# An audio tower on one core: sixteen weight folds laid out over the 32 tiles of the front stage

### Which function is being tuned?

```python
# x: (256, 256, 207), adj: (207, 207), w1: (16, 64), w2: (64, 16), wp: (16 * 207, 512)
xg = x.reshape(b, p, s2, f).transpose(0, 1, 3, 2)
h = gelu(einsum('nm,bpmd->bpnd', adj, xg) @ w1)
g = einsum('bpnd->bpmd', adj, h) @ w2     # sums adj over its other axis, per node
out = g.reshape(b, p, f * s2) @ wp        # tokens x 512
...                                       # attention, then experts
```

### What does the change do?

The folds are laid out differently over the tiles. Tiles 0 to 3 do one whole fold each (folds 0 to 3), tiles 4 to 27 do half a fold each: the tiles of a quad do fold 2·quad + 2 half 0, its half 1, then the next fold's half 0 and half 1. Tiles 28 to 31 do none. The waits are counted by halves, `wp` is loaded and its slot reused once in two tiles from tile 4 on, and each engine's loops now run over quads 1 to 6 with folds, with quad 0 and quad 7 outside.

```diff
-    FOLD_QUADS = PATCH // XS
+    FOLD_QUADS = 1 + 2 * (PATCH - XS) // XS
...
+        def folds_of(quad, s):
+            if isinstance(quad, int) and quad == 0:
+                return [(s, 0), (s, 1)]
+            return [(2 * quad + 2 + s // 2, s % 2)]
+        def fold_slot(quad, s):
+            return s % 2 if isinstance(quad, int) and quad == 0 else s // 2
+        def fold_uses(quad, s):
+            return s // 2 if isinstance(quad, int) and quad == 0 else quad + 1
+        def halves_before(quad, s):
+            return 2 * s if isinstance(quad, int) and quad == 0 else XS * quad + s + XS
...
# SyncE, per tile
-                        if with_fold:
-                            sp.wait_ge(fold_done, 2 * (XS * quad + s) + 2)
-                            load_wp(XS * quad + s + 2, s % 2)
+                        i, j = folds_of(quad, s)[-1]
+                        if with_fold and j == 1:
+                            sp.wait_ge(fold_done, 2 * i + 2)
+                            load_wp(i + 2, fold_slot(quad, s))
...
# GpSimd's queue, per tile
-                            store_fold(t, s % 2)
+                            for i, j in folds_of(quad, s):
+                                store_fold(i, j, fold_slot(quad, s))
...
# TensorE
-                def fold(i, s, uses):
+                def fold(j, s, uses):
+                    n0, nn = NODE_SPLIT[j]
                     pe.wait_ge(wp_loaded[s], 32 * uses + 32)
-                    for j, (n0, nn) in enumerate(NODE_SPLIT):
-                        for c in range(WINDOWS):
...
-                            if with_fold or (s == 0 and fold_before):
-                                pe.wait_ge(fold_copied, 2 * t)
+                            if with_fold or s == 0:
+                                pe.wait_ge(fold_copied, halves_before(quad, s))
...
                                 pe.wait_ge(y_copied[0], 2 * t + 2)
-                                fold(t, u, 2 * quad + s // 2)
+                                for _, j in folds_of(quad, s):
+                                    fold(j, fold_slot(quad, s), fold_uses(quad, s))
...
                 with pe.Fori(1, FOLD_QUADS) as quad:
                     front_quad(quad, True)
-                front_quad(FOLD_QUADS, False)
-                with pe.Fori(FOLD_QUADS + 1, QUADS_X - 1) as quad:
-                    front_quad(quad, False, fold_before=False)
-                front_quad(QUADS_X - 1, False, fold_before=False, last=True)
+                front_quad(QUADS_X - 1, False, last=True)
...
# ScalarE
-                            copy_fold(t, u, used)
+                            for i, j in folds_of(quad, s):
+                                copy_fold(i, j, fold_slot(quad, s), None if first and s < 2 else fold_uses(quad, s))
```

More of the change, by code:

```diff
@@ L229, in _ @@
                 load_x(3, 3)
-                with sp.Fori(0, FOLD_QUADS - 1) as quad:
+                front_quad(0, True)
+                with sp.Fori(1, FOLD_QUADS - 1) as quad:
                     front_quad(quad, True)
[L232 to L239, removed]
+                with sp.Fori(FOLD_QUADS - 1, QUADS_X - 1) as quad:
                     front_quad(quad, False)
@@ L273, in store_y, with store_fold @@
                     pool.dma_start(y_dram[t, n0:n0 + nn], y_out[0:nn, u, j]).then_inc(y_stored[u][j], 16)
-                def store_fold(i, s):
-                    for j, (n0, nn) in enumerate(NODE_SPLIT):
-                        pool.wait_ge(fold_copied, 2 * i + j + 1)
-                        pool.dma_start(wfold_rows[n0:n0 + nn, bass.ds(i, 1), :].squeeze(1), wfold_out[0:nn, s, j]
-                                       ).then_inc(fold_stored[s], 16)
+                def store_fold(i, j, s):
+                    n0, nn = NODE_SPLIT[j]
+                    pool.wait_ge(fold_copied, 2 * i + j + 1)
+                    pool.dma_start(wfold_rows[n0:n0 + nn, bass.ds(i, 1), :].squeeze(1), wfold_out[0:nn, s, j]
+                                   ).then_inc(fold_stored[s], 16)
                 make_identity(nc, pool, ident, ident_ready)
@@ L303, in _ @@
                     front_quad(quad, True)
-                with pool.Fori(FOLD_QUADS, QUADS_X) as quad:
-                    front_quad(quad, False)
+                front_quad(FOLD_QUADS, False)
                 store_y(XTILES - 1, 1, 1)
@@ L345, in fill_group, with front_quad @@
                         last.then_inc(first_done, 1)
-                def fold(i, s, uses):
+                def fold(j, s, uses):
+                    n0, nn = NODE_SPLIT[j]
                     pe.wait_ge(wp_loaded[s], 32 * uses + 32)
-                    for j, (n0, nn) in enumerate(NODE_SPLIT):
-                        for c in range(WINDOWS):
[L352 to L356, removed]
+                    for c in range(WINDOWS):
+                        last = nc.tensor.matmul(ps_y[0:nn, 0, j, :], adj_fold[:, c, n0:n0 + nn],
+                                                wp_in[:, s, c, :], start=(c == 0), stop=(c == WINDOWS - 1))
+                    last.then_inc(fold_done, 1)
+                def front_quad(quad, with_fold, first=False, last=False):
                     for s in range(XS):
@@ L476, in copy_y, with copy_fold @@
                                        ).then_inc(y_copied[j], 1)
-                def copy_fold(i, s, uses=None):
+                def copy_fold(i, j, s, uses=None):
+                    n0, nn = NODE_SPLIT[j]
                     if uses is not None:
                         act.wait_ge(fold_stored[s], 32 * uses)
-                    for j, (n0, nn) in enumerate(NODE_SPLIT):
-                        act.wait_ge(fold_done, 2 * i + j + 1)
-                        nc.scalar.copy(wfold_out[0:nn, s, j], ps_y[0:nn, 0, j, :]).then_inc(fold_copied, 1)
+                    act.wait_ge(fold_done, 2 * i + j + 1)
+                    nc.scalar.copy(wfold_out[0:nn, s, j], ps_y[0:nn, 0, j, :]).then_inc(fold_copied, 1)
                 def front_quad(quad, with_fold, first=False, last=False):
@@ L571, in _ @@
                     front_quad(quad, True)
-                with act.Fori(FOLD_QUADS, QUADS_X - 1) as quad:
-                    front_quad(quad, False)
                 front_quad(QUADS_X - 1, False, last=True)
```

### What did one profiled run look like?

How to read it: one execution, slowest core, us unless ns; L and a number is a source line. 1 busy time by engine, 2 the same in 40 slices (tenths; PEclk the granted TensorE clock), 3 DMA queues, 4 the chain that set the end, 5 groups by cost and what they waited for, 6 DMA issues and landing times. The chain is left out here.

```text
span 2255.2 us, 40923 instructions
## 1 busy us (share of the span) xinstructions
PE 2125.5 (94%) x16432; PEld 1447.1 (64%) x16432; DVE 1068.8 (47%) x1563; ACT 1270.3 (56%) x1777; POOL 278.9 (12%) x279
## 2 busy tenths in 40 slices
PE   6999999999999999999999997699998759999998
PEld 4666776555555555555555554477777547888886
DVE  6666786423233232222323322566666655555553
ACT  4666777766656666566665663334333326666664
POOL 1111111000000000000000000210000013434442
PEclk9999999999999999999999999799999979999999
DMA  8999999222122221122122210321111126767764
GB/s 317 333 332 338 341 364 348 84 71 71 52 70 70 62 61 55 53 70 70 51 70 70 61 38 10 119 86 65 57 57 38 57 85 183 204 175 188 195 182 75
DMA packets 182591, 294.65 MB, mean 131 GB/s; under 512 B 9189, under 2 KB 116312, under 8 KB 171736
## 3 DMA queue, kind: packets, MB, share of 16 engines
q1 hardware_dynamic: 155352, 189.74, 26.1%
q0 software_dynamic: 27136, 103.41, 14.5%
HBM read 189.83 MB, written 103.28 MB: 130 GB/s over the span
## 5 line engine op out<-in xcount | busy, mean ns | idle before, releaser
L525 ACT ACTIVATE hidden<-ps_hid 128x1024 f32<-128x1024 f32 x416 | 403.7, 1022 | 354.4 <-PE ps_hid L387 354.4
L690 DVE TENSOR_TENSOR g_sb<-ps_g,g_sb 128x512 fp32r<-128x512 f32 x208 | 143.9, 692 | 685.3 <-ACT g_sb L533 685.3
L411 PE MATMUL ps_h<-wfold_b,g_sb 128*128 128x512 f32 x1536 | 387.6, 401 | 0.0
L411 PEld LDWEIGHTS ps_h<-wfold_b,g_sb 128*128 128x128 f32 x1536 | 278.6, 188 | 161.9 <-issue 106.4
L339 PE MATMUL ps_y<-xs,adjT 32*128 32x512 f32 (+1 forms) x5120 | 305.2, 394 | 8.4 <-DVE xs L611 8.4
L339 PEld LDWEIGHTS ps_y<-xs,adjT 32*128 32x128 f32 (+1 forms) x5120 | 233.7, 165 | 84.7 <-issue 18.9
L411 PE MATMUL ps_h<-wfold_a,g_sb 128*128 128x512 f32 x960 | 242.5, 401 | 0.0
L411 PEld LDWEIGHTS ps_h<-wfold_a,g_sb 128*128 128x128 f32 x960 | 174.1, 188 | 102.4 <-issue 67.8
L397 PE MATMUL ps_g<-hidden,w2pair 128*32 128x512 f32 x1664 | 222.5, 607 | 1.3 <-ACT y_out L475 1.3
L387 PE MATMUL ps_hid<-y_split,w1t 32*128 32x512 f32 x2496 | 201.8, 426 | 1.7 <-ACT hidden L525 1.2
L1649 PE MATMUL ps_hid<-pickedT,w_sb 128*128 128x512 f32 x768 | 189.8, 397 | 1.7 <-DVE pickedT L1760 1.7
(11 more groups left out here) (154 smaller groups left out, 2303.6 us busy)
## 6 DMA issues: line engine op xcount, KB each, us to landing
x_in<-in_x SPq DMA_DIRECT2D x32, 1656.0 KB, 11.1
y_dram<-y_out POOLq DMA_DIRECT2D x32, 1024.0 KB, 6.5
w_in<-in_L_ffn_w SPq DMA_DIRECT2D x32, 1024.0 KB, 6.9
y_dram<-y_out POOLq DMA_DIRECT2D x32, 640.0 KB, 7.9
y_turned<-y_dram SPq DMA_DIRECT2D x32, 640.0 KB, 5.5
y_turned<-y_dram SPq DMA_DIRECT2D x64, 256.0 KB, 3.0
y_turned<-y_dram SPq DMA_DIRECT2D x32, 512.0 KB, 4.7
wp_in<-in_L_tok_wp SPq DMA_DIRECT2D x32, 256.0 KB, 3.8
```

The costliest lines, as they stand in the source:

```text
L411: last = nc.tensor.matmul(ps_h[:, s, :], g_sb[:, u, a, cols], wfold_at(v, 2 * n + c), start=(n == 0 and c == 0 and m == 0), stop=(n == STE ...
L525: nc.scalar.activation(hidden[:, i % 2, 2 * half:2 * half + 2, :], ps_hid[:, 2 * half:2 * half + 2, :], ACT.Gelu).then_inc(gelu_done, 1)
L690: nc.vector.tensor_tensor(g_sb[:, i % 2, PART_LOW, :], ps_g[:, i % 2, :], high(g_sb[:, i % 2, PART_HIGH, :]), ALU.subtract).then_inc(g_low, 1)
```

### How long did it take before?

| what | before |
|---|---|
| time, median of 3 | 2256.36 us (2255.41 to 2258.86) |
| time of the profiled execution / its span | 2256.91 us / 2255.2 us |
| mean granted TensorE clock | 0.978 |
| TensorE busy | 2125.5 us (94%) |
| VectorE busy | 1068.8 us (47%) |
| ScalarE busy | 1270.3 us (56%) |
| front: first and last long VectorE transpose start | 13.2 and 366.1 us |
| fold matmuls: first and last start | 31.4 and 230.7 us |

### Faster or slower?

New time over old: 1.0121, so slower.

| | before | after |
|---|---|---|
| median | 2255.89 us (2254.51 to 2258.86, 4 runs) | 2283.44 us (2281.17 to 2284.37, 4 runs) |
| ratio, 95% interval | | 1.0121 [1.0109, 1.0133] |
| profiled execution / its span | 2256.91 / 2255.2 us | 2281.17 / 2279.4 us |
| last store of the front (`y_dram`) starts | 385.45 us | 389.62 us |
| first store of `h_dram` starts | 453.25 us | 457.57 us |

The change acts in the front, yet the front accounts for 4.2 us of the 24.2 us by which the spans of the two profiled executions differ (the medians differ by 27.6). From the first to the last store of `h_dram`, the main stage, the kernel before took 943.8 us and the changed one 967.1: 23.2 us more, in code that the diff does not touch. The rest of the kernel was 3.3 us shorter.

The account below looks back on a forecast made before the run. The prediction took TensorE to bound the front, with nothing on its path removed and twelve fold visits added: 2256.4 + 2.5 = 2258.9 us, in a range of 2253.5 to 2262.5 us.

Parts of the forecast that it names:

- TensorE bounds the front, and no matmul there waits for DMA: Front: TensorE busy 30 us of 30 at clock 1.00; DMA engines 0.91 and 0.99 busy, but no matmul waits for them.
- Twelve more visits of TensorE to a fold cost 1.2 to 4.8 us, likeliest 2.5: Front: 28 switches from fill to fold instead of 16, each adding 0.10 to about 0.4 us that is not matmul work.
- the way to 2266 us: Front: whole 0.80 us weight-load pause exposed at twelve added visits, 9.6 us; chance of over 0.2% slower 0.20.
- The copy of half a fold makes no new wait: Front: the copy the next tile's fill waits for ends while TensorE still fills; one such copy instead of two, no added wait.
- Two stretches of separate code fall away, which may give back a fraction of a microsecond: Separate code removed by the new fold layout: possible saving of a fraction of a microsecond, with the last four tiles unchanged.

### Why was the prediction wrong?

The prediction was 2258.9 us in a range of 2253.5 to 2262.5; 2283.44 us was measured, against 2255.89 before.

**The main cause.** Of the 24.2 us between the spans, 23.2 us (967.1 against 943.8) arose in the tokenizer's main stage, because the change removed two of the five copies of the front quad's code and so moved the loop of that stage to a place in its code block (256 instructions, one 16.4 KB packet of the instruction queue) at which TensorE stops behind each of the loop's five branches back. With 57 increments of an unused semaphore ahead of TensorE's program, which put the loop back in its old place, the changed kernel took 2258.43 us, and its main stage 943.3 us; with the loop of the kernel before moved to the changed kernel's place, that kernel's main stage took 966.9 us.

**TensorE bounds the front, and no matmul there waits for DMA.** Held. TensorE was busy for 30 us of 30 at both stages of the changed front, and the evener DMA load (0.87 and 0.93 where it had been 0.91 and 0.99) bought nothing.

**Twelve more visits of TensorE to a fold cost 1.2 to 4.8 us, likeliest 2.5.** Held: 3.38 us over the six quads concerned, 0.28 us a visit, and far from the 9.6 us of the way to 2266 us, on which the whole pause of 0.80 us would have been exposed each time. The rest of the 4.2 us by which the front ended later lies in the start-up (0.4 us) and the last quad (0.4 us). Without the loss in the main stage the time would have been about 2260 us (2283.44 less 23.2, an estimate), inside the range. With the loop back in its place the changed kernel measured 2258.43 us, 1.0017 [1.0007, 1.0026] of the time before, but that it came so close to 2258.9 is in part luck: in its profiled execution the front's start-up ran at a granted clock of 1.00 from 25 to 30 us, where the kernel before and the changed one had 0.66, and the store that opens quad 1 started 2.0 us earlier than in the changed kernel and 1.6 us earlier than before. How many of the other executions had this start is not known.

**The copy of half a fold makes no new wait.** Held: the copy begun at 222.22 us took 0.59 us and so ended while TensorE was still in the weight loads and matmuls begun at 222.11, which last 9 us. TensorE's weight loads paused for 0.76 us behind half a fold, as they had for 0.80 us behind a whole one.

**"Two stretches of separate code fall away, which may give back a fraction of a microsecond."** This step failed. I took removed code as something that can only save time, and only in the front, and put the stages behind it at nothing. It moved everything behind it, and TensorE's 1,771-instruction loop went from a place where nearly all of it stayed loaded (25 instruction packets in the stage) to one where it was fetched again in every iteration (60 packets), with a stop of 2.0 to 2.5 us in the middle of a group of matmuls. In four of the five cases the granted clock fell behind the stop (means of the 25 us around it of 0.86, 0.93, 0.86 and 0.93 of 2.4 GHz, so part of that time was spent at 1.2 GHz; 1.00 around the first), and behind one of them twelve matmuls took 4.64 us in place of 3.03. The five long intervals are 3.2 to 5.9 us longer than 63.2 us.

**How far the mechanism is shown.** That the place of TensorE's code sets the loss is shown from both sides, by moving that code alone: once in the changed kernel, where the loss went, and once in the kernel before, where it came. In all, the loop was run at eight places (counted within a code block of 256 instructions), and three groups came out. At 205, 233 and 235 it was not fetched again, or only once (16 to 25 packets in the stage). At 9 and 62 it was fetched again (61 packets) and the stage still took 943.9 and 943.5 us. At 146, 176 and 178 it was fetched again (60 or 61 packets) and the stage took 948.1, 966.9 and 967.1 us.

The Trainium skill, "Runtime: NRT & Kernel Launch", section "Instruction fetch mechanics", says that TensorE's instruction memory holds 2,048 instructions and is refilled in blocks of 256, and that a taken branch whose target is not in the current two-page window forces a fetch of the target's page before execution can go on. The trace agrees with the block (packets of 16.4 KB). With the branch it agrees only in part: the stop comes behind the branch, but 7, 8 or 21 matmuls later, so the first of the loop's code was there in time; and at places 205 and 235 the loop, nearly seven code blocks long, branched back five times without being fetched again. A loop of 1,771 instructions fits into 2,048, yet it was fetched again at five of eight places, so fitting is not enough. I first held that the loop stays loaded only if it touches no more than seven code blocks; that fell, as it stayed at places 205 and 235, and only some 21 places in a row touch seven.

The traces show more of the losing places. The stop stands at a fixed point of the code: moved by the loop's place, it comes behind 7 matmuls at 178, behind 8 at 176 and behind 21 at 146. And it ends 2.6 to 3.3 us after the iteration's first matmul at all three places. So what TensorE waits for comes about 3 us after the branch, and the stop costs what is left of that when the work ahead of it is done: that work took 0.73 us at place 178, where the stops were 2.0 to 2.5 us, and about 2.4 us at 146, where they were 0.4 to 0.9 us and the granted clock stayed at 1.00. At places 62 and 9 there are some 130 and 190 instructions ahead of the same point, with about 4.9 us for each 68 (one of the 26 steps in an iteration), so far more than 3 us of work, and no stop of that kind was found. That what is waited for is the code block behind the one with the loop's start is an inference: the stops lie some 60 instructions ahead of the end of the first code block as I count it (14, 16 and some 45 instructions into the loop, where 78, 80 and 110 are left; estimates from two instructions a matmul), by the same amount at all three places, as they would if as much were put ahead of the program at loading.

Open are what decides whether the loop stays loaded, and the edges of that region; why the kernel before fetched part of its loop again once (9 of its 25 packets lie from 640 to 895 us, with one interval of 63.7 us); and the 3.3 us by which the changed kernel was faster behind the last store of `h_dram`. The new layout of the folds alone does not make the last: from that store to the end of the span the changed kernel took 854.8 us and the one before 858.1, but with 57 increments the changed kernel took 857.9 and with 199 the old one 856.1, each in one profiled execution.

### What carries over to other kernels?

A diff that adds or removes code on TensorE moves every loop behind it, and a long loop can gain or lose per cent by that: before explaining such a difference by the change itself, compare the stages that it does not touch, look for "issue" idle time behind a loop's branch and for the count of instruction packets, and time the kernel once more with some tens of idle instructions at the head of the engine's program. Here 27 increments of an unused semaphore did not delay TensorE's first matmul, since the engine was waiting there anyway, and gave back the whole loss of the main stage (943.3 us; 2258.56 us for the kernel in one run, against 2253.53 for the kernel before on the same chip). Try more than one count, as padding can also do harm: 199 increments cost the kernel before 23.1 us in that stage. Splitting a piece of work to even out a load that nothing waits for only adds visits, here 0.28 us each.

### What did the runs show of the hardware?

An increment of a semaphore on TensorE takes 0.15 us: 142 more of them (199 in place of 57) moved the first matmuls from 9.9 to 31.7 us. So padding of this kind is free only under a wait that is there anyway.

Fetching a whole loop again need cost next to nothing: with 87 and with 140 increments 61 packets were moved in the stage, as many as in the slow kernel, in 943.9 and 943.5 us.

In the changed kernel a stop of 2.0 to 2.5 us was followed by a lower granted clock in four of five cases. The case without it lengthened its interval by 3.2 us, the four with it by 4.4 to 5.9 us, though their stops were no longer. With the kernel before, its loop at place 176, stops of 1.8 to 2.5 us were followed by it in all five cases (0.86 to 0.93 as means of 25 us). Stops of 0.4 to 0.9 us, in the kernel before with its loop at place 146, left the clock at 1.00 in all five cases.
